# Attention values kept in on-chip memory between projection and attention

**Trace summary.** How to read it: one execution, slowest core, us unless ns; L and a number is a source line. 1 busy time by engine, 2 the same in 40 slices (tenths; PEclk the granted TensorE clock), 3 DMA queues, 4 the chain that set the end, 5 groups by cost and what they waited for, 6 DMA issues and landing times. The chain is left out here.

```text
span 1706.0 us, 32559 instructions
## 1 busy us (share of the span) xinstructions
PE 1439.1 (84%) x12048; PEld 630.3 (37%) x12048; DVE 1305.2 (77%) x1950; ACT 1147.8 (67%) x1651; POOL 604.7 (35%) x913
## 2 busy tenths in 40 slices
PE   2579999999899947389999999457999999989994
PEld 1312222222768934112222223321222222276893
DVE  7499999997653237899999996749999999765323
ACT  5648988988343414368898987565888898834341
POOL 5533233332154544422333331253223323215453
PEclk9869999999699977779999999686999999969997
DMA  8622222221024731522222211062222221102475
GB/s 233 220 75 57 73 73 72 72 56 23 1 78 140 214 109 64 177 77 59 72 70 69 74 49 23 1 221 74 58 73 73 72 71 55 23 1 79 134 215 162
DMA packets 102456, 151.07 MB, mean 89 GB/s; under 512 B 23471, under 2 KB 71871, under 8 KB 101558
## 3 DMA queue, kind: packets, MB, share of 16 engines
q1 hardware_dynamic: 91178, 139.45, 26.6%
q0 software_dynamic: 11136, 9.72, 1.9%
HBM read 98.41 MB, written 51.26 MB: 88 GB/s over the span
## 5 line engine op out<-in xcount | busy, mean ns | idle before, releaser
L979 DVE TENSOR_REDUCE maxes<-f_att_ring 128x2 f32<-128x1024 f32 x512 | 605.8, 1220 | 32.2 <-PE f_att_ring L867 10.4
L1022 ACT ACTIVATE f_att_probs<-f_att_ring 128x1024 f32<-128x1024 f32 x512 | 518.4, 1025 | 59.7 <-PE f_att_ring L888 51.9
L908 PE MATMUL f_psl<-f_att_probs,v 128*9 128x256 f32 x4096 | 317.6, 383 | 3.4 <-DVE f_att_inverse L969 3.2
L979 DVE TENSOR_REDUCE maxes<-a_att_ring 128x2 f32<-128x1024 f32 x256 | 303.0, 1220 | 15.9 <-PE a_att_ring L867 4.9
L1022 ACT ACTIVATE a_att_probs<-a_att_ring 128x1024 f32<-128x1024 f32 x256 | 259.5, 1025 | 31.7 <-PE a_att_ring L888 27.8
L867 PE MATMUL f_att_ring<-k_stack,q_stack 48*128 48x512 bf16 x1024 | 206.2, 403 | 70.3 <-DMA k_stack<-k_dram 39.0
L888 PE MATMUL f_att_ring<-q_stack,k_stack 51*128 51x512 bf16 x1024 | 201.8, 391 | 1.9 <-DVE maxes L979 1.9
L908 PE MATMUL a_att_ps_o<-a_att_probs,v 128*9 128x256 f32 x2048 | 160.2, 386 | 1.7 <-DVE a_att_inverse L969 1.6
L1355 ACT ACTIVATE f_moe_hidden<-f_moe_psh,f_moe_weights 128x256 f32<-128x256 f32 x184 | 76.9, 471 | 111.5 <-PE f_moe_psh L1302 110.7
L867 PE MATMUL a_att_ring<-k_stack,q_stack 48*128 48x512 bf16 x512 | 103.3, 404 | 36.3 <-DMA k_stack<-k_dram 20.7
L1512 POOL DMA_INDIRECT done_dram<-f_moe_rows_out,f_moe_row_token x92 | 90.4, 983 | 104.6 <-DVE f_moe_rows_out L1474 90.6
(11 more groups left out here) (202 smaller groups left out, 1880.4 us busy)
## 6 DMA issues: line engine op xcount, KB each, us to landing
f_moe_weights<-in_mlp SPq DMA_DIRECT2D x46, 578.0 KB
q_stack<-q_dram SPq DMA_DIRECT2D x96, 96.0 KB
k_stack<-k_dram SPq DMA_DIRECT2D x96, 96.0 KB
v<-v_dram SPq DMA_DIRECT2D x24, 288.0 KB, 6.6
q_dram<-f_proj_part SPq DMA_DIRECT2D x16, 384.0 KB, 3.6
k_dram<-f_proj_part SPq DMA_DIRECT2D x16, 384.0 KB, 5.1
q_stack<-q_dram SPq DMA_DIRECT2D x96, 64.0 KB
k_stack<-k_dram SPq DMA_DIRECT2D x96, 64.0 KB
```

The costliest lines, as they stand in the source:

```text
L908: last = pe.matmul(ps_o[32 * g:32 * g + VW, j % 2, q], v_sb[b % 2][:, kt, 4 * j + g, :], probs[:, (8 * j + 2 * kt + g // 2) % PROBS, g % 2 ...
L979: dve.tensor_reduce(by_pair[:, quarter, :, c], ring_slot("queries", r * UNITS + w), AX.X, ALU.max).then_inc(q_maxed, 1)
L1022: act.activation(probs[:, v % PROBS], ring_slot("keys", b * UNITS + v), ACT.Exp, scale=SCALE).then_inc(exp_done, 1)
```

**Timings so far.**

- time before, median of 3 runs: 1712.51 us (1710.81 to 1714.0)
- the profiled execution, its own time: 1707.79 us
- its span in the trace: 1706.0 us
- PE busy (matmul): 1439.1 us, 84% of the span
- DVE busy: 1305.2 us, 77%
- ACT busy: 1147.8 us, 67%
- POOL busy: 604.7 us, 35%
- DMA moved: 151.07 MB, mean 89 GB/s

**Reference program.**

```python
def _L0_ffn_ref(x, ...):
    xn = _ln(x, ln1_g, ln1_b)
    qkv = xn @ Wqkv + bqkv
    q, k, v = jnp.split(qkv, 3, axis=-1)
    ...
    attn = jax.nn.softmax(scores, axis=-1)
    ctx = jnp.einsum('bhqk,bkhd->bqhd', attn, v).reshape(b, s, d)
    x = x + ctx @ Wo + bo
    ...                              # a mixture of 8 experts and a residual MLP follow
x = x + 0.5 * _L0_ffn_ref(_layernorm(x), ...)
x = x + _L0_attn_ref(_layernorm(x), ...)          # rotary q and k, no bias
x = x + 0.5 * _L0_ffn_ref(_layernorm(x), ...)
```

**Modification.** The values get one tile for all 8 sequences, which the projection writes and the attention reads. The DRAM tensor, its 8 stores and 8 loads in each layer, the two staging buffers and the waits on them are gone. The columns of ones are filled once, at setup, instead of once in each layer.

```diff
-        self.v_sb = [sb(f"v{i}", [P, TPB, HEADS, VW]) for i in range(2)]
+        self.v_sb = sb("v", [P, BATCH, TPB, HEADS, VW])
...
-            dve.wait_ge(zeroed, 2)
+            dve.memset(k.v_sb[:, :, :, :, DH:].rearrange("p b t h w -> p (b t h) w"), 1.0).then_inc(zeroed, 1)
+            dve.wait_ge(zeroed, 3)
...  project
-        v_out = sb("v_out", [P, 2, TPB, HEADS, VW])
...
-                if s == 1:
-                    sp.wait_ge(v_moved, b + 1)
-                    sp.dma_start(k.v_dram[b], v_out[:, b % 2].rearrange("p t h w -> p (t h w)")
-                                 ).then_inc(v_stored[b % 2], 16)
...  v_slot
             eng.wait_ge(v_done, b + 1)
-            eng.wait_ge(v_ones, 1)
-            if b >= 2:
-                eng.wait_ge(v_stored[b % 2], 16 * (b // 2))
...
-                        act.copy(v_out[:, b % 2, :, :, 0:DH], v_of(ps_v[:, b % 2])).then_inc(v_moved, 1)
+                        act.copy(k.v_sb[:, b, :, :, 0:DH], v_of(ps_v[:, b % 2])).then_inc(v_moved, 1)
...
-            dve.memset(v_out[:, :, :, :, DH:], 1.0).then_inc(v_ones, 1)
...
-                        dve.tensor_tensor(v_out[:, b % 2, :, :, 0:DH], v_of(ps_v[:, b % 2]),
+                        dve.tensor_tensor(k.v_sb[:, b, :, :, 0:DH], v_of(ps_v[:, b % 2]),
...  attend
-            load_v(k, sp, 0, 0, v_loaded)
             for r in range(BATCH + 1):
-                if 1 <= r < BATCH:
-                    sp.wait_ge(v_loaded, 16 * r)
-                    if r >= 2:
-                        sp.wait_ge(pv_done, BLOCKS // 2 * (r - 1))
-                    load_v(k, sp, r, r % 2, v_loaded)
...
-                        pe.wait_ge(v_loaded, 16 * b + 16)
...
-                        ps_o[32 * g:32 * g + VW, j % 2, q], v_sb[b % 2][:, kt, 4 * j + g, :],
+                        ps_o[32 * g:32 * g + VW, j % 2, q], v_sb[:, b, kt, 4 * j + g, :],
```

More of the change, by code:

```diff
@@ L114, in __init__ @@
         self.k_dram = dram("k_dram", [BATCH, PARTS, P, SEQ], BF16)
-        self.v_dram = dram("v_dram", [BATCH, P, TPB * HEADS * VW], F32)
         self.o_dram = dram("o_dram", [P, TPB * SEQ], F32)
@@ L479, in project @@
         part = sb("part", [P, SLOTS, PARTS, SEQ], BF16)
-        v_out = sb("v_out", [P, 2, TPB, HEADS, VW])
         projected, taken, whole, first, less1, second, *third = map(sem, (
             "projected", "taken", "whole", "first", "less1", "second", "third0", "third1"))
-        v_done, v_moved, v_ones = map(sem, ("v_done", "v_moved", "v_ones"))
+        v_done, v_moved = map(sem, ("v_done", "v_moved"))
         stored = [sem(f"stored{i}") for i in range(SLOTS)]
-        v_stored = [sem(f"v_stored{i}") for i in range(2)]
         if rope:
@@ L665, in _ @@
                         third_part(pool, n)
-    return [*((st, 16 * len(range(i, N, SLOTS))) for i, st in enumerate(stored)),
-            *((st, 16 * BATCH // 2) for st in v_stored)]
+    return [(st, 16 * len(range(i, N, SLOTS))) for i, st in enumerate(stored)]
 STACK_LOADS = 12
@@ L692, in load_parts @@
         load_piece(k, sp, b, par, half, sem, piece)
-def load_v(k, sp, b, par, sem):
-    sp.dma_start(k.v_sb[par][:].rearrange("p t h w -> p (t h w)"), k.v_dram[b]).then_inc(sem, 16)
 def attend(k, loads, stores, w_out, w_groups, bias, dst, name, ps_o=None, follow=None):
@@ L752, in attend @@
         m_part = sb("m_part", [MR, QUARTERS, P], BF16)
-        *loaded, v_loaded = loads
+        loaded = loads
         o_zeroed = sem("o_zeroed")
@@ L1533, in first_loads @@
 def first_loads(k, name):
-    return [k.sem(f"{name}_{n}") for n in ("loaded0", "loaded1", "v_loaded")]
+    return [k.sem(f"{name}_{n}") for n in ("loaded0", "loaded1")]
 def ffn_layer(k, name, first, out=None):
```

**Estimate beforehand.** VectorE's maxima were taken to pace attention, with the gain at the seam, where values wait for staging buffers and delay the stack: 12 + 4 + 1.5 = 17.5 us, so 1695 us, 1687 to 1706 in 8 cases of 10.

**Effect.** The edit hardly moved the run time (-0.42%).

| | before | after |
|---|---|---|
| time, median of 17 runs each, side by side | 1710.81 us (1707.18 to 1714.0) | 1704.64 us (1697.78 to 1709.3) |
| ratio after / before | | 0.9958, 95% interval 0.995 to 0.9966 |
| the profiled execution, its own time | 1707.79 us | 1704.64 us |
| its span in the trace | 1706.0 us | 1702.8 us |
| PE busy | 1439.1 us | 1441.3 us |

The kernel is faster by 6.2 us between the medians, about a third of the 17.5 us forecast. 14.2 MB of transfers are gone, and VectorE and TensorE work as long as before.

A forecast was written before the change was run, and what follows sets the result against it.

The forecast's parts named there:

- the 24 loads inside attention: Inside attention, where VectorE's maxima set the pace and values land far ahead of use: removing them should give nothing.
- 6 us in each FFN layer, about 4 in the rotary one: At the seam between projection and attention: gain from removed waits, stores and queue time, 12 us in both FFN layers together.
- two waits read off the rows: At the first layer's seam: 2.77 us holding back the last keys and 2.56 us of SyncE's queue, overlapping in part.
- a quicker landing of the last stack piece: At the seam in the FFN layers: the piece lands about 2 us quicker with no values ahead of it.
- 4 was forecast: At the seam in the FFN layers: the last stack piece leaves about 4 us earlier.
- 1.5 us of the 4.9 us of waits for the second half of the stack: Waits of 3.4 us in the FFN layers and 1.5 in the rotary one; 1.5 us of them counted as gain.
- The terms on the added work: At setup: one strided fill of ones, under 1 us by estimate and beside the input loads.
- The way in which the time was to end higher: Second half no sooner, TensorE gives 16 us back, setup fill delays first normalisation a microsecond or two: 1714 us; slower 0.02.

**Why the prediction was right in its direction and wrong in its size.**

What bounds the kernel where the change acts, and where the gain is made, was right. The prediction said that the 24 loads inside attention were worth nothing and that the gain lies at the seam between projection and attention (here measured from the first instruction that reads a projection's product to the first row maximum). The seven later sequences of each layer take 277.3 us with and without the change, and with the loads alone put back the kernel took 1706.1 us against 1704.6 with the change and 1710.8 before; the 1.5 us are not clear of the noise. With the stores alone put back, read by nobody and with no buffer to wait for, it took 1711.4 us (0.9996 to 1.0014 of the time before). So the gain is that of the stores of values, and its main cause is the time of their rows on the DMA engines ahead of the first half of the stack (the stacked queries and keys of the first sequence, without which no score matmul starts): with the same stores, issues and waits, but an eighth of the rows, 8.2 of the 10.2 us that whole stores cost the three seams were gone.

The step that failed is the term "6 us in each FFN layer, about 4 in the rotary one". The seams gained 3.1 and 3.5 us in the FFN layers and 2.3 in the rotary one, 8.9 in place of 16. It was built from two waits read off the rows, VectorE's for a buffer and SyncE's at the issue of a store, and a quicker landing of the last stack piece. The last piece did leave 3.25 us sooner (4 was forecast), but it was under way for 8.75 us (73.00 to 81.75) as against 8.64 before, and not 2 us less. The waits were not costs of their own: they came back or moved with the load of the DMA engines (with whole stores and no buffers SyncE again stood 2.57 us at a store; with the stores gone it stood 1.84 us at a stack piece), and adding one to the other counts one queue twice. What a values store costs is its share of that queue, eight packets of about 95 ns or about 0.8 us on every engine; four were issued in the 16 us ahead of the last piece in the first layer, which makes about 3 us by estimate, and 3.1 were measured. That four is the right count is a fit to this one layer and not shown.

Why the landing did not shorten: in the last 3 us before the first score matmul the DMA share is 0.13 to 0.14, two of 16 engines, in the kernel before and after alike. Of the last store of keys, issued behind the stack, 13 engines were done 6 us before the last two (77.5 and 83.7 us in the changed kernel). The stack's pieces of 3 and 2 slots are single transfers with the slots outermost, and their rows are what these two engines still hold. With each slot loaded by a transfer of its own, of the same bytes, the last piece needed 3.4 us and not 8.8, and the time fell to 1694.3 us, 10.4 below the change alone. The Trainium skill, page "DMA: Bandwidth & Descriptors", section "Rules for kernel authors", says that a transfer whose outermost dimension is smaller than 16, such as a leading broadcast of c copies, is confined to at most c engines. By that rule these pieces use 3 or 2 engines; the trace agrees, with the share of 0.13 that goes away when the slots are loaded one by one, and with the 16 completions of the last store of keys, which are all there by 78.9 us then and not by 83.7.

The term "1.5 us of the 4.9 us of waits for the second half of the stack" was worth nothing. The matmuls' waits did disappear, but they were TensorE's slack: VectorE sets the pace there, and its first 19 row maxima took 21.59 us in one piece in both kernels.

Not in the sum at all was the TensorE clock, and in the traced pair it took back about half of what the seams gained. After the stand at the seam TensorE runs at a granted clock of 0.50 (1.2 GHz). These windows of the first layer hold its return to 2.4 GHz (columns: window, its length, busy us of TensorE's matmuls, its weight loads, VectorE, ScalarE and GpSimd, granted clock, DMA share, GB/s), the kernel before:

```profile
112.00:114.00 2.00, 2.00 (x22) 0.36 (x20) 1.54 (x2) 1.52 (x2) 0.00 (x0) 0.81 0.37 94
```

and the changed kernel:

```profile
110.00:112.00 2.00, 2.00 (x20) 0.44 (x16) 1.28 (x2) 1.02 (x1) 0.00 (x0) 0.73 0.16 59
```

A mean of 0.81 puts the rise at 112.8, one of 0.73 at 111.1, or 27.9 and 29.3 us after the first score matmul: the clock rose only 1.7 us earlier where the work had started 3.1 us earlier. The first sequences of the three layers lost 1.5 us. That this is the clock is borne out by the 15 first sequences of the five traces with the stack loaded in its old pieces: the later the clock rises in a sequence, the longer it takes, from 39.2 us (rise 27.2 us after the first maximum) over 39.7 (28.3) and 40.2 (29.3) to 40.5 (30.3), with the values stores and without. At the end of attention the clock fell once more in all three layers of the changed kernel, and in one before. The kernel before there, in the first layer:

```profile
408.00:411.40 3.40, 1.81 (x28) 0.46 (x20) 3.05 (x3) 2.46 (x4) 0.45 (x1) 1.00 0.04 9
```

and the changed kernel:

```profile
408.00:411.40 3.40, 3.40 (x28) 0.46 (x20) 0.62 (x2) 1.88 (x2) 0.00 (x0) 0.50 0.08 14
```

The same 28 matmuls keep TensorE busy for 3.40 us at a clock of 0.50 and for 1.81 us at full clock. A layer with this dip takes 26.7 us from the last maximum to the first output, one without it 25.3, or 2.9 us in the pair. Whether the stores have a part in that stays open. Of the seven kernels traced, the three with whole stores of values (before, before with the stack slot by slot, and stores put back) had it in one layer of three, and the four without them, or with an eighth of them, in all three. But each trace is one execution, and two of the three with whole stores are among the fastest of their kernel (1707.79 us of 1707.18 to 1714.0, and 1708.77 us, the fastest of twelve). Executions of one kernel do differ with the clock: of 20 of the kernel before, those with a mean granted clock of 0.911 took 1711.9 to 1714.4 us, those with 0.912 took 1707.8 to 1711.4, and those with 0.913 or 0.914 took 1707.7 to 1710.8. How much of the 2.7 us between the 8.9 of the seams and the 6.2 of the medians is the clock stays open too; no run held the clock fixed.

The terms on the added work held: the fill of ones took 0.48 us at setup and delayed nothing (the first statistics started at 5.84 us, 5.90 before). The way in which the time was to end higher, an earlier start with the second half of the stack no sooner, did not come about: in the first layer its first load left at 83.92 us, 87.53 before.

**What to carry to other kernels.**

Waits for a buffer, long issues and late landings around one DMA queue are several faces of one backlog: as a first estimate, price a removed transfer by its time on the engine that finishes last (its packets there, times the number of such transfers ahead of the one that is awaited), and do not add the waits. Before a start that waits for loads, read the DMA share of the last microseconds: 0.13 was the sign here that two of 16 engines held it up, and the outermost dimension of the transfers was then worth more than bytes removed elsewhere (10.4 us on top of the change, which itself gave 6.2). An earlier start can buy less than it moves: here the TensorE clock had to rise again behind it, and with the stack loaded slot by slot a small transfer inside attention was awaited that had not been before (up to 3.5 us in one piece).

**What the runs showed of the hardware that was not expected.**

- With loads of 24 and 16 rows of 4 KB whose outermost dimension was 3 or 2 slots, two of 16 engines finished the next store 6 us after 13 others (83.7 and 77.5 us); as transfers of 8 rows each, the same bytes were there 3.4 us after the last issue in place of 8.8.
- The time of an issue on SyncE followed the backlog: 2.56 us for a values store before and 0.59 us for the same store with the stack loaded slot by slot; 1.84 and 1.63 us for other transfers once the stores were gone, 0.26 to 0.48 us at the same place with the slots loaded one by one.
- In the first layer the granted clock rose about 28 us after the first score matmul in one trace and about 29 us in the other, so part of an earlier start runs at half clock; a fall at the end of attention went with 1.4 us more (26.7 us in place of 25.3 from the last maximum to the first output).
